# A perceiver block: expert weights as float16 halves, split by VectorE during the attention stream

## The diff under test

m1 is no longer kept as float32. Each expert's megabyte is loaded to one staging tile, and VectorE makes two float16 tiles of it, 64 times the value rounded (high) and the rest (low), a quarter of the tile at a time (512 columns, one operation each for high and low). The first four experts' m2 is treated in the same way, at chunks 3, 6, 41 and 44; the other four are still loaded as float32 after the stream. The staging tile also holds the weights and small tiles of the start.

The sent tokens are split too: 16 of an expert's 32 columns now hold the high half and 16 the low half, scaled by 1/16. One product with the high half of m1 and one with the low half thus gives rows for high tokens and rows for low tokens. These rows are turned as they are, and VectorE adds each pair behind the turn; ScalarE applies relu. For the first group VectorE then makes the low half of the hidden values, and the down products run in float16. For the second group they stay float32, with zeros (written by GpSimd) in the other 16 columns.

```diff
@@ -83,7 +84,7 @@
-        "slot": np.broadcast_to(np.where(np.arange(E * EW) % EW < C, np.arange(E * EW), -1), (P, E * EW)),
+        "slot": np.broadcast_to(np.arange(E * EW) // EW * EW + np.arange(E * EW) % C, (P, E * EW)),
     }
...
@@ -111,7 +112,10 @@
-        m1_sb = sb("m1_sb", [P, E, KT, F])
+        m1_hi = sb("m1_hi", [P, E, 4, 512], FP16)
+        m1_lo = sb("m1_lo", [P, E, 4, 512], FP16)
+        m2_hi = sb("m2_hi", [P, EG, 4, 512], FP16)
+        m2_lo = sb("m2_lo", [P, EG, 4, 512], FP16)
         wo_sb = sb("wo_sb", [P, KT, D + 1])
...
@@ -171,9 +168,12 @@
         ident_q = ssb("ident_q", [P, P], FP16)
-        q_first = ssb("q_first", [P, NPAIR, PR, STEP], FP16)
-        k_first = ssb("k_first", [P, KT, FIRST], FP16)
-        kst_first = ssb("kst_first", [P, NPAIR, FIRST], FP16)
+        stage = ssb("stage", [P, 4, 512])
+        w_f = stage[:, 0:2, :].rearrange("p e (n d) -> p (e n) d", d=D)
+        wk_f, wv_f = w_f[:, 0:KT, :], w_f[:, KT:2 * KT, :]
+        q_first = stage[:, 2, :].bitcast(FP16).rearrange("p (j r s) -> p j r s", j=NPAIR, r=PR)
+        k_first = stage[:, 3, 0:32].bitcast(FP16).rearrange("p (e k) -> p e k", e=KT)
+        kst_first = stage[:, 3, 32:160].bitcast(FP16).rearrange("p (j k) -> p j k", j=NPAIR)
         wk_hi = ssb("wk_hi", [P, KT, D], FP16)
...
@@ -183,7 +183,10 @@
-        m2_sb = sb("m2_sb", [P, E, FT, D])
+        m2_sb = sb("m2_sb", [P, EG, FT, D])
+        x1 = sb("x1", [P, D + 1])
+        std_rows = sb("std_rows", [P, T])
+        causal_r = sb("causal_r", [P, P])
         x1b = sb("x1b", [P, D + 1])
...
@@ -209,9 +212,10 @@
         disp_t = sb("disp_t", [P, NG, T])
-        xd_t = sb("xd_t", [P, KT, E * EW])
+        xd_t = sb("xd_t", [P, KT, E, 2, C], FP16)
+        hid_sum = sb("hid_sum", [P, NG, 2, 4 * EG, C])
         hid = [sb(f"hid{g}", [P, F]) for g in range(NG)]
-        hid_t = [sb(f"hid_t{g}", [P, FT, P]) for g in range(NG)]
+        hid_t = [sb("hid_t0", [P, FT, EG, 2, C], FP16), sb("hid_t1", [P, FT, EG, 2, C])]
         eo = [sb(f"eo{g}", [P, D]) for g in range(NG)]
...
@@ -345,7 +349,13 @@
             e = it - HEAD // RING
-            sp.dma_start(m1_sb[:, e, :, :], m1[e]).then_inc(pro("m1"), 16)
+            sp.dma_start(stage[:, :, :], m1[e]).then_inc(pro("experts"), 16)
+        def down_load(sp, i):
+            sp.dma_start(stage[:, :, :], m2[i]).then_inc(pro("experts"), 16)
+        DOWN_AT = {3: 0, 6: 1, NCH - 8: 2, NCH - 5: 3}
...
@@ -384,6 +394,8 @@
                     expert_load(sp, c.it)
+                if first and c.it is None and c.u in DOWN_AT:
+                    down_load(sp, DOWN_AT[c.u])
             chunks(sp, body)
...
@@ -787,7 +799,37 @@
                     dve_centring(dve, c.u - 3)
+                if first:
+                    dve_experts(dve, c)
             chunks(dve, body)
+        def dve_split(dve, hi, lo, quarters, last, n):
+            for a in quarters:
+                nc.vector.tensor_scalar(hi[:, a, :], stage[:, a, :], GROWN, None, ALU.mult).then_inc(pro("expert_hi"), 1)
+            dve.wait_ge(pro("expert_hi"), 4 * n + quarters[-1] + 1)
+            for a in quarters:
+                op = nc.vector.scalar_tensor_tensor(out=lo[:, a, :], in0=stage[:, a, :], scalar=GROWN, in1=hi[:, a, :],
+                                                    op0=ALU.mult, op1=ALU.subtract)
+            if last:
+                op.then_inc(pro("split"), 1)
+        def dve_experts(dve, c):
+            if c.it is None:
+                for at_chunk, i in DOWN_AT.items():
+                    n = i if i < 2 else E + i
+                    if c.u == at_chunk + 1:
+                        dve.wait_ge(pro("experts"), 16 * (n + 1))
+                        dve_split(dve, m2_hi[:, i], m2_lo[:, i], (0, 1), False, n)
+                    if c.u == at_chunk + 2:
+                        dve_split(dve, m2_hi[:, i], m2_lo[:, i], (2, 3), True, n)
+            elif c.u >= 2:
+                e = c.it - HEAD // RING
+                if c.u == 2:
+                    dve.wait_ge(pro("experts"), 16 * (c.it - HEAD // RING + 3))
+                quarters = {2: (0, 1), 3: (2,), 4: (3,)}[c.u]
+                dve_split(dve, m1_hi[:, e], m1_lo[:, e], quarters, c.u == RING, c.it - HEAD // RING + 2)
...
@@ -899,6 +941,12 @@
+        def xd_rows(e):
+            return s_ps[0][:, e * 512:e * 512 + E * EW].rearrange("p (x h c) -> p x h c", x=E, h=2)
+        def hid_bank(g, n):
+            return o_ps[n][:, :] if g == 0 else s_ps[0][:, n * 512:(n + 1) * 512]
         block = ctx.enter_context(nc.Block())
...
@@ -945,6 +993,7 @@
             nc.gpsimd.memset(v_bd[:, :, :], 0.0).then_inc(epi("v_bd_zero"), 1)
+            nc.gpsimd.memset(hid_t[1][:, :, :, 1, :], 0.0).then_inc(epi("v_bd_zero"), 1)
             pool.wait_ge(ln1("var"), 1)
...
@@ -986,22 +1035,23 @@
-                act.wait_ge(epi("xd_ps"), 1)
-                nc.scalar.activation(xd_t[:, 0, :], s_ps[0][:, 0:E * EW], ACT.Copy).then_inc(epi("xd_t_a"), 1)
+                for e in range(KT):
+                    act.wait_ge(epi("xd_ps"), e + 1)
+                    nc.scalar.activation(xd_t[:, e, :, 0, :], xd_rows(e)[:, :, 0, :], ACT.Copy, scale=ROWS_DOWN)\
+                      .then_inc(epi("xd_hi"), 1)
                 act.wait_ge(epi("neg_top"), 1)
                     act.wait_ge(epi("up"), 2 * g + 1)
-                    nc.scalar.activation(hid[g][:, 0:F // 2], s_ps[g][:, 0:F // 2], ACT.Relu)\
-                      .then_inc(epi("hid_a"), 1)
+                    nc.scalar.activation(hid[g][:, 0:F // 2], s_ps[g][:, 0:F // 2], ACT.Copy, scale=1.0 / GROWN)\
+                      .then_inc(epi("hid_act"), 1)
                 for g in range(NG):
-                    act.wait_ge(epi("hid_t_ps"), g + 1)
-                    hid_ps = o_ps[0] if g == 0 else s_ps[0]
-                    nc.scalar.activation(hid_t[g][:, 0:FT // 2, :],
-                                         hid_ps[:, 0:F // 2].rearrange("p (f s) -> p f s", f=FT // 2),
-                                         ACT.Copy).then_inc(epi("hid_t_a"), 1)
+                    for n in range(2):
+                        act.wait_ge(epi("hid_dve"), (2, 3, 7, 8)[2 * g + n])
+                        nc.scalar.activation(hid_t[g][:, 4 * n:4 * n + 4, :, 0, :].rearrange("p f i c -> p (f i) c"),
+                                             hid_sum[:, g, n, :, :], ACT.Relu).then_inc(epi("hid_act"), 1)
...
@@ -1120,8 +1170,11 @@
             dve_variance(dve, ln2, x2)
-            dve.wait_ge(epi("xd_ps"), KT)
-            nc.vector.tensor_copy(xd_t[:, 1, :], s_ps[0][:, 512:512 + E * EW]).then_inc(epi("xd_t_b"), 1)
+            for e in range(KT):
+                dve.wait_ge(epi("xd_hi"), e + 1)
+                nc.vector.scalar_tensor_tensor(out=xd_t[:, e, :, 1, :], in0=xd_rows(e)[:, :, 1, :], scalar=ROWS_DOWN,
+                                               in1=xd_t[:, e, :, 0, :], op0=ALU.mult, op1=ALU.subtract)\
+                  .then_inc(epi("xd_lo"), 1)
             dve.wait_ge(ln2("rstd"), 1)
...
@@ -1135,17 +1188,36 @@
-            for g in range(NG):
+            def dve_hidden(g):
                 dve.wait_ge(epi("up"), 2 * g + 2)
-                nc.vector.tensor_scalar(hid[g][:, F // 2:F], s_ps[g][:, F // 2:F], 0.0, None, ALU.max)\
-                  .then_inc(epi("hid_b"), 1)
-                dve.wait_ge(epi("hid_t_ps"), g + 1)
-                hid_ps = o_ps[1][:, :] if g == 0 else s_ps[0][:, F // 2:F]
-                nc.vector.tensor_copy(hid_t[g][:, FT // 2:FT, :], hid_ps.rearrange("p (f s) -> p f s", f=FT // 2))\
-                  .then_inc(epi("hid_t_b"), 1)
+                nc.vector.tensor_scalar(hid[g][:, F // 2:F], s_ps[g][:, F // 2:F], 1.0 / GROWN, None, ALU.mult)\
+                  .then_inc(epi("hid_dve"), 1)
+            def dve_hidden_sum(g, n):
+                dve.wait_ge(epi("hid_t_ps"), 2 * g + n + 1)
+                halves = hid_bank(g, n).rearrange("p (f h c) -> p f h c", h=2, c=C)
+                nc.vector.tensor_reduce(hid_sum[:, g, n, :, :], halves.rearrange("p f h c -> p f c h"), AX_X, ALU.add)\
+                  .then_inc(epi("hid_dve"), 1)
+            def dve_hidden_low(n):
+                dve.wait_ge(epi("hid_act"), 3 + n)
+                nc.vector.scalar_tensor_tensor(out=hid_t[0][:, 4 * n:4 * n + 4, :, 1, :].rearrange("p f i c -> p (f i) c"),
+                                               in0=hid_sum[:, 0, n, :, :], scalar=0.0,
+                                               in1=hid_t[0][:, 4 * n:4 * n + 4, :, 0, :].rearrange("p f i c -> p (f i) c"),
+                                               op0=ALU.max, op1=ALU.subtract).then_inc(epi("hid_dve"), 1)
+            dve_hidden(0)
+            dve_hidden_sum(0, 0)
+            dve_hidden_sum(0, 1)
+            dve_hidden_low(0)
+            dve_hidden(1)
+            dve_hidden_low(1)
+            dve_hidden_sum(1, 0)
+            dve_hidden_sum(1, 1)
             for g in range(NG):
                 dve.wait_ge(epi("down"), g + 1)
```

(77 more changed lines are left out.)

## The program it belongs to

```python
def reference(x, ctx_1024, ...):               # x 1x128x256, ctx 1x12544x256, float32
    x = x + _L0_xattn_ref(_layernorm(x), ctx_1024, ctx_1024, Wq, Wk, Wv, Wo, bo)   # 16 heads of 16
    x = x + _L0_attn_ref(_layernorm(x), W1, b1, W2, b2)                            # masked, no softmax
    x = x + _L0_ffn_ref(_layernorm(x), wg, w1, w2)
    return x

def _L0_ffn_ref(x, wg, w1, w2):                # 8 experts, top-1, 16 places each
    ...
    l_aux, combine, dispatch = _top1_gate(x2d, wg)
    ...
    dispatched = jnp.einsum('szfc,szm->zfcm', dispatch, xr)
    E = w1.shape[0]
    di = dispatched.reshape(E, -1, m)
    h = jax.nn.relu(jnp.einsum('ecm,emh->ech', di, w1))    # w1: 8 x 256 x 1024
    eo = jnp.einsum('ech,ehm->ecm', h, w2)                 # w2: 8 x 1024 x 256
    ...
    out = jnp.einsum('szfc,zfcm->sm', combine, eo)
```

## Baseline

| what | value |
|---|---|
| time, median of 3 | 335.99 us (335.69 to 340.49) |
| the profiled execution: its own time, its span | 338.41 us, 336.6 us |
| TensorE busy | 324.9 us (97%) |
| ScalarE busy | 251.0 us (75%) |
| VectorE busy | 95.0 us (28%) |
| GpSimd busy | 65.5 us (19%) |
| granted clock, mean | 0.995 |
| chain that ended last | TensorE 92%, VectorE 3% |

### One profiled run, no edit

How to read it: one execution, slowest core, us unless ns; L and a number is a source line. 1 busy time by engine, 2 the same in 40 slices (tenths; PEclk the granted TensorE clock), 3 DMA queues, 4 the chain that set the end, 5 groups by cost and what they waited for, 6 DMA issues and landing times.

```text
span 336.6 us, 14580 instructions
## 1 busy us (share of the span) xinstructions
PE 324.9 (97%) x6275; PEld 260.2 (77%) x6278; DVE 95.0 (28%) x191; ACT 251.0 (75%) x318; POOL 65.5 (19%) x72
## 2 busy tenths in 40 slices
PE   6899999999999999999999999999999999989995
PEld 2678888888888888888888888888888888766352
DVE  7423343422112131313131313121222212054521
ACT  4588888888788889888888888888888887811120
POOL 7422121212121121212121212121212120020000
PEclk9799999999999999999999999999999999999999
DMA  6357733337455373373554642824643422039910
GB/s 191 99 176 244 200 101 113 116 123 234 134 178 179 109 238 120 109 249 107 148 199 138 212 146 80 274 82 140 218 131 104 130 78 95 4 100 423 424 59 19
DMA packets 35701, 52.42 MB, mean 156 GB/s; under 512 B 6740, under 2 KB 26964, under 8 KB 33620
## 3 DMA queue, kind: packets, MB, share of 16 engines
q1 hardware_dynamic: 35380, 51.76, 46.2%
q10 hardware_dynamic: 288, 0.20, 0.2%
HBM read 32.52 MB, written 0.13 MB: 97 GB/s over the span
## 4 chain that ended last, share of the span: by engine, by line
PE 92%; DVE 3%; ACT 1%; DMA 1%; issue 1%; ACTq 0%; DVEq 0%
PE o_ps L483 27%; PE k_ps L431 20%; PE v_ps L447 19%; PE s_ps L468 16%; PE s_ps L1278 2%; DMA c_sb<-in_consts 1%; ACT weights_f L646 1%; PE k_ps L1297 1%; PE v_ps L1297 1%; DVE wk_lo L734 1%; PE s_ps L540 1%; PE k_ps L514 0%; PE s_ps L1227 0%; DVE attn L1079 0%; PE o_ps L1195 0%
## 5 line engine op out<-in xcount | busy, mean ns | idle before, releaser
L646 ACT ACTIVATE weights_f<-s_ps 128x1024 f32<-128x1024 f32 x196 | 189.9, 1021 | 41.0 <-PE s_ps L468 40.4
L392 POOL TENSOR_TENSOR ctx_lo<-ctx_f,ctx_hi 128x512 f16<-128x512 f32 x49 | 56.6, 1156 | 211.4 <-ACT ctx_hi L622 211.4
L483 PE MATMUL o_ps<-weights_f,v_st 128*17 128x128 f32 x3136 | 96.1, 273 | 0.2 <-ACT weights_f L646 0.2
L695 DVE SCALAR_TENSOR_TENSOR k_lo<-k_ps,k_hi 128x512 f16<-128x512 f32 x49 | 33.9, 692 | 198.7 <-ACT k_hi L628 198.7
L483 PEld LDWEIGHTS o_ps<-weights_f,v_st 128*17 128x17 f32 x3136 | 81.2, 97 | 6.1 <-ACT weights_f L646 0.5
L468 PE MATMUL s_ps<-q_st,kst 64*128 64x128 f16 x1568 | 61.5, 217 | 0.5 <-ACT weights_f L646 0.4
L468 PEld LDWEIGHTS s_ps<-q_st,kst 64*128 64x128 f16 x1568 | 44.0, 94 | 21.9 <-issue 17.7
L447 PE MATMUL v_ps<-wv_hi,ctx_hi 128*128 128x256 f16 x196 | 37.4, 273 | 0.0
L447 PE MATMUL v_ps<-wv_hi,ctx_lo 128*128 128x256 f16 x196 | 37.4, 273 | 0.0
L447 PE MATMUL v_ps<-wv_lo,ctx_hi 128*128 128x256 f16 x196 | 37.4, 273 | 0.0
L431 PE MATMUL k_ps<-ctx_hi,wk_hi 128*128 128x256 f16 x192 | 37.1, 275 | 0.0
(11 more groups left out here) (191 smaller groups left out, 131.8 us busy)
## 6 DMA issues: line engine op xcount, KB each, us to landing
m_sb<-in_m SPq DMA_DIRECT2D x16, 1024.0 KB, 6.9
ctx_f<-in_ctx_t SPq DMA_DIRECT2D x49, 256.0 KB, 2.8
kst<-k_hi SPq DMA_DIRECT2D x98, 128.0 KB, 2.1
kst<-k_lo SPq DMA_DIRECT2D x49, 128.0 KB, 2.1
w_sb<-in_w SPq DMA_DIRECT2D x1, 768.0 KB
m_sb<-in_wk SPq DMA_DIRECT2D x1, 256.0 KB, 3.2
wq_sb<-in_wq SPq DMA_DIRECT2D x2, 128.0 KB, 4.4
m_sb<-in_wv SPq DMA_DIRECT2D x1, 256.0 KB, 4.6
```

The source lines that it names most:

```text
L392: nc.gpsimd.tensor_tensor(ctx_lo[b][:, :, :], ctx_f[c.parity(k)][:, :, :], ctx_hi[b][:, :, :], ALU.subtract).then_inc(s("ctx_lo"), 1)
L483: mm = nc.tensor.matmul(o_ps[half][PR * j:PR * j + VC, col:col + T], v_st[b][:, t, half * HH + h, :], weights_of(c, i)[:, w:w + T], start= ...
L646: nc.scalar.activation(weights_of(c, i)[:, :], s_ps[i % 2][:, :], ACT.Exp).then_inc(s("weights"), 1)
L695: nc.vector.scalar_tensor_tensor(out=k_lo[b][:, :, :], in0=k_ps3, scalar=1.0 / GROWN, in1=k_hi[b][:, :, :], op0=ALU.mult, op1=ALU.subtract ...
```

## Expected

Stream bound by TensorE (97% busy), the expert stage behind it again a TensorE chain: up products save 3.8 us, down products 1.7, additions cost 1.0, net 4.5. 336.0 - 4.5 = 331.5 us, range 330.0 to 334.5.

## On the chip

Change in run time: -1.2%.

The changed kernel takes 333.02 us (median of 6, 331.62 to 335.44) against 336.83 us for the kernel before (median of 6). The ratio is 0.9878, with a 95% interval of 0.9836 to 0.992: 1.2% faster, 4.1 us by the ratio.

The account below looks back on a forecast made before the run.

Parts of the forecast that it names:

- the starting point: Whole kernel: 336.0 us taken as the time before the change, from which 4.5 us are subtracted.
- The up products: Expert stage: 32 float32 products become 64 float16 ones, 3.5 us in place of 7.3, saving 3.8 us.
- the down products: Expert stage, first group: each half of the tiles takes 0.9 us as float16 halves, not 1.73, saving 1.7 us.
- splitting the token rows: Expert stage, before the up products: the split of the turned rows adds about 0.1 us to the chain.
- the first turn waiting for VectorE's copy: Expert stage: the turn waits for VectorE's copy of the second half, adding 0.3 us to the chain.
- pair sum and low half: Expert stage, before the first down products: with relu, about 0.6 us of VectorE's work not covered.
- VectorE's splits would come in its idle time: Stream: VectorE, free for 4.42 us of each 5.7 us chunk, takes the splits; TensorE is expected not to notice.
- under 1 us late: Stream: the next k_lo comes under 1 us late; keys needing it start some 2 us later.
- 2.4 us of waiting: Stream: the megabyte lands some 7 us after its issue, so VectorE may wait about 2.4 us for it.
- 2.8 us of work: Stream: two quarters are four VectorE operations of at most 0.69 us, 2.8 us.
- The strongest case against: Expert stage: 32-column float16 products don't run four abreast, 21 us not 10.8, about 347 us; slower by over 2%: 0.05.
- bounded both by 0.69: Stream: each VectorE operation on a quarter, high or low, takes at most 0.69 us.

## Afterwards

### Why the prediction was right

The prediction was 331.5 us, within 330.0 to 334.5; measured were 333.02 us. It expected 4.5 us less than before, and the medians differ by 3.8 us (4.1 us by the ratio). Of the 1.5 us between forecast and time 0.8 is the starting point, 336.0 us where the kernel before then took 336.83; the other 0.7 is the saving. In the two profiled executions the expert stage became 4.35 us shorter and the stream 0.22 us longer; another 0.30 us lie at the very end and aren't shown to be the change's.

**Main cause.** The change made the kernel 1.2% faster because the expert stage, a chain of TensorE's products, needs less column time: a float32 up product of four experts side by side took 0.91 us (7.27 us for eight of them), and the two float16 ones in its place take 0.215 us each. The stage went from 19.40 to 15.05 us in the profiled executions. The same 32 float32 up products of 512 columns took 7.27 us; as 64 float16 products they take 1.05 + 1.84 + 0.87 = 3.76 us. The first group's down products went from 1.73 + 1.86 to 1.06 + 0.99 us. Four runs bear on this. With every up product done twice the stage grew by 2.96 us (2.9 were expected from 0.215 us for each four products). With all up products in one column group of TensorE, so that none run side by side, it grew by 9.80 us, and the kernel took 342.66 us (one execution, on another chip). With m2's part of the change undone the stage took 16.31 us, so that 3.09 of the 4.35 us come from m1 and 1.26 us from m2; the kernel took 334.74 us, and its up products were as fast with the DMA engines full, so the transfers that m2's part saves aren't the cause. And with only the splits and early loads added to the kernel before, its stage stayed at 19.40 us and its time within the interval (ratio 1.0016, 0.999 to 1.0043).

**The size of the saving.** The up products were expected to save 3.8 us and saved 3.5; the down products 1.7 us, and 1.5 were saved. Both terms were the count of steps times the pace of a full-width float16 product (0.11 us for 256 columns in the stream), and that pace held for products of 32 columns too.

**What was added to the chain.** Expected were 0.1 us for splitting the token rows, 0.3 us of the first turn waiting for VectorE's copy, and 0.6 us for pair sum and low half. Measured: 0.14 us (the first up product starts 1.46 us behind the sending product instead of 1.32), 0.03 us, and 0.48 us between the end of the last up part (318.19) and the first down product (318.67). The second was mis-sized: VectorE's small steps ahead of that copy ended at 315.45 us, just as the second up part did, so the copy (315.49 to 316.18) ran beside the next up part, which the program puts ahead of the turn. The second group's down products took 0.1 us more (3.56 against 3.45), which the sum hadn't. Net 4.35 us in the stage against 4.5.

**The stream.** The claim was that VectorE's splits would come in its idle time, with the next low half of the keys (k_lo) under 1 us late, so that TensorE wouldn't notice. That is nearly so: from the first scores to the expert stage the chain took 296.40 us against 296.18. But it did notice once, where k_lo, which one of VectorE's operations makes of k_ps behind ScalarE's k_hi, came too late for the next chunk's products. VectorE's timeline in the changed kernel, in the loop's first round:

```profile
81.00 1.40 DVE L809 TENSOR_SCALAR m_hi<-stage 128x512 f32 x2 [4.35 <-DMA stage<-in_m]
82.52 1.30 DVE L812 SCALAR_TENSOR_TENSOR m_lo<-stage,m_hi 128x512 f32 x2
83.73 0.69 DVE L707 SCALAR_TENSOR_TENSOR k_lo<-k_ps,k_hi 128x512 f16<-128x512 f32 x1
```

and the waits of TensorE in that stretch:

```profile
PE k_ps L443 <- DVE k_lo L707: 0.6, 1, 0.6
```

The megabyte took 7.5 us to land (median 5.0). Expected were 2.4 us of waiting for it and 2.8 us of work; VectorE waited 4.35 us and worked 2.7, in which its two high quarters took 1.40 us in place of 0.76, and k_lo started 2.7 us after k_hi had ended (81.03 to 83.73), not under 1 us. TensorE then stood 0.6 us. With m2's part undone it stood 0.6 us at the same place, and with all up products in one column group 0.3 us in a later round, both behind a late transfer too (VectorE waited 5.00 and 3.74 us). With the up products issued expert by expert, or done twice, VectorE waited 2.34 and 1.90 us in the first round and there was no such wait; from the first scores to the expert stage they took 295.76 and 295.74 us. So this wait comes with a late transfer, up to 0.6 us in some executions. The step that missed is the 2.4 us of waiting and with it the "under 1 us late"; the conclusion was off by half a microsecond.

**The other side.** The strongest case against, that float16 products of 32 columns wouldn't run four abreast, would have given some 347 us. With this forced on the up products alone, by one column group for all, the kernel took 342.66 us. In the change itself they do run four abreast: the same product of all four experts starts every 0.215 us. The Trainium skill, "TensorEngine Tiling (Array Packing)", Tiling Modes, says that different tiles can execute their weight loads and matmuls in parallel; the trace agrees: with four groups a set of four float16 products took 0.215 us, with one group 0.86 us.

**What the profile of one pair would have told wrongly.** The two spans differ by 5.9 us. Of this, 2.07 us lie ahead of the stream's first scores, where the kernel before ran at a granted clock of 0.50 (1.2 GHz) behind a wait and the changed one at 1.00 (2.4 GHz). The kernel with m2's part undone, which has the changed kernel's start, also had 0.50 at 8 to 10 us and its first scores at 16.51 us. And the kernel before with only the splits and early loads added, which has the start of the kernel before, had its first scores at 15.18 us, as the changed one (15.19). That part is chance, not the change.

### What to carry to other kernels

Where a stage is a chain of float32 matmuls that leave half of their stationary columns empty, put the high and low halves of one operand side by side there: two float16 products then replace a float32 one and take half its time, here 3.76 us for 7.27. The second operand's split and the sum of the pairs come on top, here 0.6 us of the chain. Pay for the splits in an engine and a stretch with idle time, but price each split with its transfer at its latest and not at its median, since only then does one see who is held up. And before a difference of two profiles is read as the change's, cut both spans at the same events and ask which stretch the change can have touched.

### What was not expected of the hardware

- Order of issue didn't matter to products of different column groups. Issued four in a row for one group, they still ran four abreast, one step each 0.215 us; the first up part took 1.42 us against 1.05, and the next two together 1.87 against 1.84. And with all up products in one group, three down products of the other groups began at 328.22 us, ahead of two up products issued before them (328.43 and 328.64 us). The Trainium skill, "TensorE: Matmul & The Clock Gate", Part 3 on packing small matmuls, calls matmuls "strict FIFO, no reordering" in start and end. These runs show otherwise: in strict order of issue an up part issued four in a row would have needed 13 steps, 2.8 us. The measurement decides here.
- VectorE's high quarter (128x512, float32 in SBUF to float16) took 0.42 us, the low one 0.69 us; the prediction had bounded both by 0.69. Four operations took 2.1 us where nothing held them.
- Beside GpSimd's operation that makes the low half of the context (ctx_lo, 1.16 us, here 80.62 to 81.78) one such high quarter took 1.06 us in place of 0.42. The six profiled executions with splits hold nine such cases: each time VectorE's operation began in the first half of GpSimd's, and two high quarters took 1.06 and 1.38 us, seven low ones 1.60 to 1.65 us in place of 0.69. Where VectorE's had begun first it kept its pace, and GpSimd's took up to 1.70 us. The k_lo operation, which has one of its two inputs in PSUM, ran beside ctx_lo in nearly every chunk and kept its 0.69 us. The Trainium skill, "GPSIMD Engine Reference", Specifications, states that GpSimd shares its SBUF interfaces with VectorE, with contention where VectorE's instruction uses a two-port mode or two SBUF inputs. The traces fit that; no run here took GpSimd's operation away.
